# Centring moved to another PSUM bank, and the order of all five engines written anew around it

## The chip, the cores and the metric

One core of a Trainium2 chip. The time is device microseconds of one execution; the number given is the median of several runs. The span is the profiled part of one execution.

## The reference

Input x is 8 sequences of 750 tokens with 64 features. Four parts follow each other, all in float32:

```
t    = tanh(tanh(x @ W_in[0] + b) @ W_in[1] + b)
t    = |core| * t * t
t    = tanh(tanh(t @ W_out[1] + b) @ W_out[0] + b)
h    = conv15(t, stride 2)                      # along time: 375 tokens out
n    = layernorm(h)
att  = relu(causal(q @ k.T)) / max(row, 1) @ v @ Wo.T
h2   = h + att
xn   = layernorm(h2)
gate = softmax over the two largest of xn @ gate_w + gate_b   (16 experts)
moe  = sum over experts of gate * (relu(xn @ w1 + b1) @ w2 + b2)
out  = h2 + layernorm(xn + moe) * gamma + beta
```

## The kernel before

The 8 sequences are worked as 4 groups g of 2 (PAIR), the two sequences side by side in the 128 partitions (2 x 64 features). Tokens stand in tiles of 125 (TOK), three per sequence behind the convolution (NR); features by tokens is 128x375.

Every engine runs a list of steps in a fixed order, written out as text in `plan` (L249 to L289) and played by `walk` (L291). A step is named kind, group, number: T is the first four layers and the convolution, A attention and the gates, F the end of a group, S setup, X (on the vector engine only) laying the input out, `gate` the product of an expert's gate with the input (xg), `in` and `out` the two matrices of one expert, b the term of b2. One name stands on several engines: A2.3 on TensorE is a group of matmuls, on ScalarE and VectorE what reads them. Semaphores join them (`Signal`, L29); an engine stops at the first step in its list whose wait is not met.

Steps that the change and the prediction speak of:

- T.0 transposes the input tiles (TensorE) and copies them out of PSUM (VectorE); T.1 to T.4 are the four layers, T.5 is the convolution (20 matmuls, L835) and its copy (ScalarE), T.6 to T.8 the first layernorm. X.0 (`lay`, L633) waits for the input's DMA.
- A.0 transposes the normalised tokens to xn_t, A.1 makes q_t, A.2 and A.3 the logits (into banks a0 and a1, L867), read by ScalarE (relu of the blocks off the diagonal, L437) and VectorE (cap of the diagonal blocks, L695), both into attn. A.4 is attn times tokens, A.5 the output matrix. On VectorE A.5 to A.7 add it and do the second layernorm, with a pow on GpSimd (A.6, L530). A.8 transposes the result to xa_t, A.9 makes the gate's logits, A.9 to A.11 on VectorE find the two largest and the gates, A.12 transposes them (TensorE, L902), copies them to gates_t (ScalarE, L454), and on SP writes them to DRAM and reads them back spread over 64 partitions (gate_all), in 9 chunks of experts: 0, 1, 2-3, 4-5 and so on.
- `gate` e (L771) multiplies xa_t by gate_all of expert e into one of 4 buffers xg, and so waits for the `in` of four experts before. `in` (L934) fills one pair of banks z, in turn z0 and z1; ScalarE's relu (L468) writes hid, one of 3 buffers; `out` (L947) adds up in y over all 16 experts.
- F.0 copies y (half on ScalarE L459, half on VectorE L741) to y_t. F.1 (L913, 12 matmuls) turns it token-major and subtracts the mean in one, into bank z0; F.2 adds xn2 (VectorE L745, cent_F) and squares (ScalarE), F.3 is the variance and the pow, F.4 (three operations, L754 to L760) makes y_out, F.5 stores it.

Because F.1 writes z0, it has to go where that bank is free, behind the relu of the next group's expert 0, and the next group's expert 2 has to wait until VectorE has read it:

```
pe.wait_ge(hid_ready.sem, min(E * (g + 1) + 1, NG * E))      # in F.1
...
if g and e == 2:                                             # in expert_in
    pe.wait_ge(ln_cent["F"].sem, ln_cent["F"].after(g - 1, 1))
```

Attention of group g+2 lies between the experts of group g up to its A.5, and goes on among those of group g+1.

## Time and profile before

| | us |
|---|---|
| median of 3 runs | 194.6 (194.28 to 195.3) |
| profiled execution, its own time | 194.28 |
| its span | 192.1 |
| first expert matmul starts | 71.12 |
| VectorE busy | 112.5 |
| ScalarE busy | 90.3 |
| GpSimd busy | 37.7 |

The difference between the profiled execution's time and its span lies around the span. In the page, PE is TensorE, PEld its weight loads, DVE VectorE, ACT ScalarE, POOL GpSimd, SP SyncE; L12 is line 12 of the kernel. A wait in brackets behind a row is the idle time ahead of it on its engine and what ended it.

### The profile page before, as it was taken

The page shows a single profiled execution, that of the slowest core. Times are in us where ns is not written, and L with a number is a line of the kernel's source. Part 1 is how long each engine was busy: PE and PEld are TensorE (multiplying, and loading weights), DVE is VectorE, ACT ScalarE, POOL GpSimd, SP SyncE. Part 2 cuts the span into 40 slices and gives each one's busy share as a digit, 9 for nine tenths or more (in the row PEclk, how much of TensorE's full clock was granted, in tenths as well). Part 3 has the DMA queues.
Part 4 walks back from the last instruction along what each step waited for, and adds up shares of the span by engine and source line. Part 5 has one row for each costly group of instructions (what it writes and reads, how often), then busy time and mean ns, then how long its engine had stood idle before and what let it go on. Part 6 is the DMA issues. An engine that isn't in the chain of part 4 may idle for free.

```text
span 192.1 us, 3827 instructions
## 1 busy us (share of the span) xinstructions
PE 162.3 (85%) x1474; PEld 92.4 (48%) x1474; DVE 112.5 (59%) x283; ACT 90.3 (47%) x158; POOL 37.7 (20%) x52
## 2 busy tenths in 40 slices
PE   0789599998852989999998999999999988999810
PEld 0455367685731845443455353453754435455410
DVE  0644556638697268867249987467698345572141
ACT  0223356546323137655545636547365662666410
POOL 6553001154331102400002510003032001120030
PEclk9999999999995599999999999999999999999995
DMA  5229445830000279600269720369500589420001
GB/s 157 58 76 206 99 73 136 134 75 2 3 0 0 68 203 243 148 0 3 52 198 235 181 45 7 101 195 246 118 0 13 105 241 247 102 45 0 0 3 40
DMA packets 18781, 18.54 MB, mean 97 GB/s; under 512 B 8898, under 2 KB 15084, under 8 KB 18761
## 3 DMA queue, kind: packets, MB, share of 16 engines
q1 hardware_dynamic: 17778, 17.58, 37.6%
q0 software_dynamic: 272, 0.39, 1.4%
q10 hardware_dynamic: 713, 0.32, 0.6%
q8 instruction: 12, 0.20, 0.5%
q14 instruction: 6, 0.05, 0.1%
HBM read 17.32 MB, written 0.96 MB: 95 GB/s over the span
## 4 chain that ended last, share of the span: by engine, by line
PE 43%; SPq 14%; DMA 13%; issue 13%; POOL 7%; DVE 5%; ACT 1%; POOLq 1%; DVEq 0%; ACTq 0%
PE y L947 14%; PE z L934 14%; DMA w_last<-in_L_ffn_w_dram 6%; SPq L369 5%; SPq L365 3%; PE a L867 3%; SPq L336 3%; DMA out_dram<-y_out 3%; POOL w_s L526 3%; PE z L835 2%; PE a L876 2%; DMA gate_all<-gates_dram 2%; DMA filt_row<-n_L_tok_conv_filter_dram 2%; PE z L913 2%; PE a L897 2%
## 5 line engine op out<-in xcount | busy, mean ns | idle before, releaser
L468 ACT ACTIVATE hid<-z 128x750 f32<-128x750 f32 x64 | 50.7, 796 | 36.7 <-PE z L934 36.3
L947 PE MATMUL y<-hid,w_s 64*64 64x375 f32 x512 | 59.1, 483 | 0.3 <-ACT hid L468 0.3
L934 PE MATMUL z<-xg,w_s 64*64 64x375 f32 x512 | 58.8, 477 | 0.0
L771 DVE TENSOR_TENSOR xg<-xa_t,gate_all 128x375 f32<-128x375 f32 x64 | 35.8, 584 | 19.8 <-PE z L934 11.0
L934 PEld LDWEIGHTS z<-xg,w_s 64*64 64x64 f32 x512 | 22.5, 132 | 19.1 <-issue 15.5
L947 PEld LDWEIGHTS y<-hid,w_s 64*64 64x64 f32 x512 | 19.9, 131 | 19.5 <-ACT hid L468 9.4
L530 POOL TENSOR_TENSOR stat_A<-stat_A,minus_half 125x6 f32<-125x6 f32 x4 | 5.8, 1460 | 51.6 <-DVE stat_A L592 51.5
L530 POOL TENSOR_TENSOR stat_F<-stat_F,minus_half 125x6 f32<-125x6 f32 x4 | 6.0, 1503 | 41.4 <-DVE stat_F L592 41.4
L695 DVE SCALAR_TENSOR_TENSOR attn<-a,causal_cap 125x125 f32<-125x125 f32 (+1 forms) x16 | 5.3, 351 | 13.0 <-PE a L867 12.5
L530 POOL TENSOR_TENSOR stat_T<-stat_T,minus_half 125x6 f32<-125x6 f32 x4 | 5.7, 1431 | 36.4 <-DVE stat_T L592 36.4
L637 DVE COPY x_in<-x_raw 125x384 f32<-125x384 f32 x8 | 4.0, 546 | 10.6 <-DMA x_raw<-in_x_dram 10.6
L818 PE MATMUL z<-buf_b,w_tok 128*128 128x375 f32 x24 | 10.2, 551 | 0.0
L835 PEld LDWEIGHTS z<-buf_a,conv_w 125*125 125x125 f32 x60 | 8.9, 234 | 1.8 <-issue 1.6
L835 PE MATMUL z<-buf_a,conv_w 125*125 125x128 f32 x60 | 9.3, 323 | 0.0
L913 PE MATMUL z<-centring,y_t 128*125 128x128 f32 x48 | 6.2, 279 | 3.1 <-DVE y_t L741 2.6
L407 ACT ACTIVATE buf_a<-z,vec_cols 128x375 f32<-128x375 f32 x12 | 6.5, 570 | 4.3 <-PE z L818 4.1
L867 PE MATMUL a<-q_t,xn_t 64*125 64x375 f32 (+2 forms) x48 | 7.9, 436 | 0.4 <-ACT gates_t L454 0.4
L806 PE MATMUL z<-ident,x_in 125*128 125x125 f32 x18 | 3.7, 368 | 5.2 <-DVE x_in L637 5.2
L913 PEld LDWEIGHTS z<-centring,y_t 128*125 128x125 f32 x48 | 5.5, 187 | 5.2 <-issue 2.8
L437 ACT ACTIVATE attn<-a 125x250 f32<-125x250 f32 (+1 forms) x16 | 5.0, 328 | 3.8 <-PE a L867 3.0
L876 PE MATMUL a<-attn,xn 125*64 125x375 f32 (+2 forms) x48 | 6.0, 382 | 0.9 <-DVE attn L695 0.9
L818 PE MATMUL z<-buf_a,w_tok 128*128 128x375 f32 x12 | 5.7, 608 | 1.0 <-DVE buf_a L644 1.0
(138 smaller groups left out, 201.8 us busy)
## 6 DMA issues: line engine op xcount, KB each, us to landing
gate_all<-gates_dram SPq DMA_DIRECT2D x56, 187.5 KB, 4.2
gate_all<-gates_dram SPq DMA_DIRECT2D x16, 93.8 KB, 2.8
w_s<-in_L_ffn_w_dram SPq DMA_DIRECT2D x2, 504.0 KB
w_last<-in_L_ffn_w_dram SPq DMA_DIRECT2D x2, 504.0 KB
x_raw<-in_x_dram SPq DMA_DIRECT2D x4, 187.5 KB
out_dram<-y_out SPq DMA_DIRECT2D x8, 93.8 KB
w_s<-in_L_ffn_w_dram SPq DMA_DIRECT2D x1, 512.0 KB, 11.0
x_raw<-in_x_dram SPq DMA_DIRECT2D x3, 168.0 KB
```

Of the source, the lines that this page charges most:

```text
L369: sp.dma_start(w1_s[last], b1.unsqueeze(0)).then_inc(ld_w1, 16)
L407: act.activation(dst[:, halves[h]], banks[h][:, 0:HT], ACT.Tanh, bias=bias).then_inc(said.sem, 1)
L468: act.activation(hid[:, n % HID], z_pair[e % 2][:, :, 0:TO], ACT.Relu).then_inc(hid_ready.sem, 1)
L530: nc.gpsimd.tensor_tensor(stat[k][:, 2, :], stat[k][:, 1, :], minus_half[:], ALU.pow).then_inc(ln_rstd[k].sem, 1)
L771: nc.vector.tensor_tensor(xg[:, n % XG], xa_t[g % 2][:], gate_all[:, e], ALU.mult).then_inc(xg_ready.sem, 1)
L818: mm(banks[h][:, 0:HT], w_tok[:, (0, 1, 3)[s - 1], :], src[g][:, halves[h]], start=True, stop=True).then_inc(said.sem, 1)
L835: ins = mm(banks[0][0:TOK, r * P:(r + 1) * P], conv_w[:, c - 2 * r + 1, :], by_tile(buf_a[g])[:, c, :], start=c == cs[0], stop=c == cs[-1])
L867: ins = mm((a0, a1)[b][0:TOK, at:at + (NR - m) * TOK], xn1_t[f, m * TOK:(m + 1) * TOK], q_t[f, m * TOK:TO], start=True, stop=True)
L876: ins = mm(a0[b * D:(b + 1) * D, m * TOK:TO], xn1[g][:, PAIR * m + b, :], attn[:, b, at[m]:at[m] + (NR - m) * TOK], start=m == 0, stop=m = ...
L913: ins = mm(z[0][0][0:TOK, r * P:(r + 1) * P], y_t[:, h, r * TOK:(r + 1) * TOK], centring[:], start=h == 0, stop=h == 1)
L934: ins = mm(z[e % 2][b][q, 0:TO], w1_s[f, e, q], xg[f, n % XG], start=True, stop=True)
L947: ins = mm(y[h][b * D:(b + 1) * D, 0:TO], w2_s[q, e, :], hid[q, (E * g + e) % HID, b], start=e == 0, stop=e == E - 1)
```

## The change

F.1 writes bank a1 of attention instead of z0. It no longer waits for the relu of the next group's expert 0 but for the copy gates_t of the next group (the last reader of a1), and A(g+2).2, the next writer of a1, waits for VectorE's F(g).2. The wait ahead of expert 2 goes away. VectorE reads a1 in F.2. All five lists in `plan` are written anew: the same steps, in another order. 

```diff
--- before.py
+++ after.py
@@ -248,44 +248,44 @@
 
         plan = {
             "tensor": """
-                T0.0 T0.1 T1.0 S0.8 S0.1 T0.2 S0.2 T2.0 T0.3 T0.4 T1.1 T2.1 T1.2 T0.5 T2.2 T1.3 T3.0 T1.4 T2.3 A0.0
-                T3.1 A0.1 T2.4 A0.2 T1.5 A0.3 T3.2 A0.4 A0.5 T3.3 T2.5 T3.4 A0.8 A0.9 A1.0 A1.1 A0.12 A1.2 T3.5
-                A1.3 A1.4 in0.0 A1.5 in0.1 out0.0 in0.2 out0.1 in0.3 out0.2 in0.4 out0.3 in0.5 b0.0 in0.6 out0.4
+                T0.0 T0.1 T1.0 S0.8 S0.1 T0.2 S0.2 T2.0 T0.3 T0.4 T1.1 T2.1 T1.2 T2.2 T0.5 T1.3 T3.0 T2.3 T1.4 T2.4
+                A0.0 A0.1 T3.1 A0.2 T1.5 A0.3 A0.4 T3.2 A0.5 T2.5 T3.3 A0.8 A0.9 A1.0 T3.4 A1.1 A0.12 A1.2 A1.3
+                T3.5 A1.4 in0.0 in0.1 A1.5 out0.0 in0.2 out0.1 in0.3 out0.2 in0.4 out0.3 b0.0 in0.5 out0.4 in0.6
                 A1.8 out0.5 in0.7 A1.9 A2.0 out0.6 in0.8 A2.1 out0.7 in0.9 out0.8 in0.10 out0.9 in0.11 out0.10
-                A1.12 in0.12 A2.2 out0.11 in0.13 A2.3 out0.12 in0.14 A2.4 out0.13 in0.15 A2.5 out0.14 in1.0 out0.15
-                in1.1 F0.1 out1.0 out1.1 in1.2 in1.3 A2.8 out1.2 in1.4 A3.0 out1.3 A2.9 A3.1 b1.0 in1.5 out1.4
-                in1.6 out1.5 in1.7 out1.6 in1.8 out1.7 A2.12 in1.9 A3.2 out1.8 in1.10 A3.3 out1.9 in1.11 A3.4
-                out1.10 in1.12 A3.5 out1.11 in1.13 out1.12 in1.14 out1.13 in1.15 out1.14 in2.0 out1.15 in2.1 A3.8
-                F1.1 A3.9 out2.0 in2.2 out2.1 in2.3 out2.2 in2.4 out2.3 in2.5 b2.0 in2.6 out2.4 in2.7 out2.5 A3.12
-                out2.6 in2.8 out2.7 in2.9 out2.8 in2.10 out2.9 in2.11 out2.10 in2.12 out2.11 in2.13 out2.12 in2.14
-                out2.13 in2.15 out2.14 in3.0 out2.15 in3.1 F2.1 out3.0 out3.1 in3.2 in3.3 out3.2 in3.4 out3.3 in3.5
+                A1.12 in0.12 out0.11 in0.13 out0.12 in0.14 out0.13 in0.15 out0.14 out0.15 F0.1 in1.0 in1.1 A2.2
+                out1.0 in1.2 out1.1 A2.3 out1.2 in1.3 A2.4 out1.3 in1.4 A2.5 b1.0 in1.5 out1.4 in1.6 out1.5 in1.7
+                out1.6 in1.8 out1.7 in1.9 out1.8 A2.8 in1.10 out1.9 A2.9 A3.0 out1.10 in1.11 A3.1 in1.12 out1.11
+                in1.13 out1.12 in1.14 out1.13 in1.15 out1.14 A2.12 out1.15 F1.1 A3.2 A3.3 A3.4 in2.0 in2.1 A3.5
+                out2.0 in2.2 out2.1 in2.3 out2.2 in2.4 out2.3 in2.5 b2.0 in2.6 out2.4 A3.8 out2.5 in2.7 A3.9 out2.6
+                in2.8 out2.7 in2.9 out2.8 in2.10 out2.9 in2.11 out2.10 in2.12 out2.11 in2.13 A3.12 out2.12 in2.14
+                out2.13 in2.15 out2.14 out2.15 F2.1 in3.0 in3.1 out3.0 in3.2 out3.1 in3.3 out3.2 in3.4 out3.3 in3.5
                 b3.0 in3.6 out3.4 in3.7 out3.5 in3.8 out3.6 in3.9 out3.7 in3.10 out3.8 in3.11 out3.9 in3.12 out3.10
                 in3.13 out3.11 in3.14 out3.12 in3.15 out3.13 out3.14 out3.15 F3.1""",
             "scalar": """
-                S0.0 T0.1 T0.2 T0.3 T1.1 T0.4 T2.1 T1.2 T0.5 T2.2 T0.6 T1.3 A0.0 T2.3 T1.4 A0.1 T3.1 A0.2 T1.5 A0.3
-                T3.2 A0.4 T1.6 T2.4 A0.5 T3.3 T2.5 A0.8 A1.0 A1.1 T2.6 A0.10 T3.4 A0.12 A1.2 T3.5 A1.3 A1.4 T3.6
-                in0.0 in0.1 in0.2 A1.5 in0.3 in0.4 in0.5 in0.6 A1.8 in0.7 A2.0 in0.8 A2.1 in0.9 A1.10 in0.10 in0.11
-                A1.12 in0.12 A2.2 in0.13 A2.3 in0.14 A2.4 in0.15 in1.0 F0.0 A2.5 in1.1 F0.2 in1.2 in1.3 A2.8 in1.4
-                A3.0 A3.1 in1.5 in1.6 A2.10 in1.7 in1.8 A2.12 in1.9 A3.2 in1.10 A3.3 in1.11 A3.4 in1.12 in1.13 A3.5
-                in1.14 in1.15 in2.0 F1.0 in2.1 A3.8 F1.2 in2.2 in2.3 in2.4 A3.10 in2.5 in2.6 in2.7 A3.12 in2.8
-                in2.9 in2.10 in2.11 in2.12 in2.13 in2.14 in2.15 in3.0 F2.0 in3.1 F2.2 in3.2 in3.3 in3.4 in3.5 in3.6
+                S0.0 T0.1 T0.2 T0.3 T1.1 T0.4 T2.1 T1.2 T2.2 T0.5 T1.3 T0.6 T2.3 A0.0 T1.4 A0.1 T3.1 A0.2 T1.5 A0.3
+                A0.4 T1.6 T2.4 T3.2 A0.5 T2.5 T3.3 A0.8 A1.0 T2.6 A1.1 A0.10 A0.12 T3.4 A1.2 A1.3 T3.5 A1.4 in0.0
+                in0.1 T3.6 in0.2 A1.5 in0.3 in0.4 in0.5 in0.6 A1.8 in0.7 A2.0 in0.8 A2.1 in0.9 A1.10 in0.10 in0.11
+                A1.12 in0.12 in0.13 in0.14 in0.15 F0.0 in1.0 F0.2 in1.1 A2.2 in1.2 A2.3 in1.3 A2.4 in1.4 in1.5 A2.5
+                in1.6 in1.7 in1.8 in1.9 A2.8 in1.10 A3.0 in1.11 A3.1 in1.12 in1.13 A2.10 in1.14 in1.15 A2.12 F1.0
+                F1.2 A3.2 A3.3 A3.4 in2.0 in2.1 in2.2 A3.5 in2.3 in2.4 in2.5 in2.6 A3.8 in2.7 in2.8 in2.9 in2.10
+                A3.10 in2.11 in2.12 in2.13 A3.12 in2.14 in2.15 F2.0 F2.2 in3.0 in3.1 in3.2 in3.3 in3.4 in3.5 in3.6
                 in3.7 in3.8 in3.9 in3.10 in3.11 in3.12 in3.13 in3.14 in3.15 F3.0 F3.2""",
             "vector": """
-                X0.0 T0.0 X1.0 T1.0 S0.8 S0.1 X2.0 T0.2 X3.0 S0.2 T2.0 T0.4 S0.5 T1.2 T0.6 T0.7 T2.2 T3.0 T0.8 T1.4
-                S0.6 T2.4 A0.2 A0.3 T1.6 T3.2 A0.5 T1.7 A0.6 A0.7 T3.4 T1.8 A0.9 T2.6 A0.10 A0.11 T2.7 A1.2 T2.8
-                A1.3 T3.6 gate0.0 gate0.1 gate0.2 gate0.3 A1.5 T3.7 gate0.4 gate0.5 A1.6 gate0.6 gate0.7 gate0.8
-                T3.8 A1.7 gate0.9 gate0.10 gate0.11 A1.9 gate0.12 A1.10 gate0.13 A1.11 gate0.14 gate0.15 A2.2 A2.3
-                gate1.0 gate1.1 gate1.2 A2.5 F0.0 gate1.3 gate1.4 A2.6 F0.2 gate1.5 F0.3 A2.7 gate1.6 F0.4 gate1.7
-                gate1.8 A2.9 A2.10 gate1.9 A2.11 gate1.10 gate1.11 gate1.12 gate1.13 A3.2 gate1.14 A3.3 gate1.15
-                gate2.0 A3.5 gate2.1 gate2.2 A3.6 gate2.3 gate2.4 A3.7 F1.0 gate2.5 F1.2 A3.9 gate2.6 A3.10 gate2.7
-                F1.3 gate2.8 A3.11 gate2.9 F1.4 gate2.10 gate2.11 gate2.12 gate2.13 gate2.14 gate2.15 gate3.0
-                gate3.1 gate3.2 gate3.3 gate3.4 F2.0 gate3.5 F2.2 F2.3 gate3.6 gate3.7 F2.4 gate3.8 gate3.9
+                X0.0 T0.0 X1.0 T1.0 S0.8 S0.1 X2.0 T0.2 S0.2 T2.0 T0.4 X3.0 S0.5 T1.2 T2.2 T0.6 T0.7 T3.0 T0.8 T1.4
+                S0.6 T2.4 A0.2 A0.3 T1.6 A0.5 T1.7 A0.6 T3.2 A0.7 T1.8 T2.6 A0.9 T3.4 A0.10 T2.7 A0.11 T2.8 A1.2
+                A1.3 gate0.0 gate0.1 gate0.2 T3.6 gate0.3 A1.5 gate0.4 T3.7 A1.6 gate0.5 gate0.6 gate0.7 A1.7
+                gate0.8 gate0.9 T3.8 gate0.10 gate0.11 A1.9 gate0.12 A1.10 gate0.13 A1.11 gate0.14 gate0.15 F0.0
+                gate1.0 gate1.1 gate1.2 F0.2 gate1.3 gate1.4 gate1.5 A2.2 F0.3 gate1.6 A2.3 F0.4 gate1.7 gate1.8
+                A2.5 gate1.9 gate1.10 A2.6 gate1.11 gate1.12 A2.7 gate1.13 gate1.14 A2.9 gate1.15 A2.10 A2.11 F1.0
+                F1.2 F1.3 A3.2 F1.4 A3.3 gate2.0 gate2.1 gate2.2 gate2.3 gate2.4 gate2.5 A3.5 gate2.6 gate2.7 A3.6
+                gate2.8 gate2.9 A3.7 gate2.10 gate2.11 A3.9 gate2.12 A3.10 gate2.13 gate2.14 A3.11 gate2.15 F2.0
+                F2.2 gate3.0 F2.3 gate3.1 gate3.2 gate3.3 F2.4 gate3.4 gate3.5 gate3.6 gate3.7 gate3.8 gate3.9
                 gate3.10 gate3.11 gate3.12 gate3.13 gate3.14 gate3.15 F3.0 F3.2 F3.3 F3.4""",
             "gpsimd": """
-                T0.7 S0.10 S0.11 S0.12 S0.13 A0.6 T1.7 F0.0 T2.7 T3.7 A1.6 A2.6 F0.3 F1.0 A3.6 F1.3 F2.0 F2.3 F3.0
+                T0.7 S0.10 S0.11 S0.12 S0.13 A0.6 T1.7 F0.0 T2.7 A1.6 T3.7 F0.3 F1.0 A2.6 F1.3 F2.0 A3.6 F2.3 F3.0
                 F3.3""",
             "sync": """
-                A0.12 A1.12 F0.5 A2.12 A3.12 F1.5 F2.5 F3.5""",
+                A0.12 A1.12 F0.5 A2.12 F1.5 A3.12 F2.5 F3.5""",
         }
 
         def walk(engine, stages):
@@ -742,7 +742,7 @@
                 elif s == 2:
                     dve.wait_ge(y_turned.sem, y_turned.after(g, 1))
 
-                    nc.vector.tensor_tensor(cent["F"][:].rearrange("p j d -> p (j d)"), z[0][0][0:TOK, 0:NJ * D],
+                    nc.vector.tensor_tensor(cent["F"][:].rearrange("p j d -> p (j d)"), a1[0:TOK, 0:NJ * D],
                                             xn2[g % 3][:].rearrange("p j d -> p (j d)"),
                                             ALU.add).then_inc(ln_cent["F"].sem, 1)
                 elif s == 3:
@@ -858,6 +858,8 @@
                         pe.wait_ge(qt_ready.sem, qt_ready.after(g, 1))
                         if g:
                             pe.wait_ge(gates_t_ready.sem, gates_t_ready.after(g - 1, 1))
+                        if g >= 2:
+                            pe.wait_ge(ln_cent["F"].sem, ln_cent["F"].after(g - 2, 1))
                     else:
                         pe.wait_ge(off_ready.sem, off_ready.after(g, PAIR))
                         pe.wait_ge(diag_ready.sem, diag_ready.after(g, PAIR))
@@ -906,11 +908,11 @@
                 if s == 1:
                     if g == 0:
                         pe.wait_ge(centring_ready, 1)
-                    pe.wait_ge(hid_ready.sem, min(E * (g + 1) + 1, NG * E))
+                    pe.wait_ge(gates_t_ready.sem, gates_t_ready.after(min(g + 1, NG - 1), 1))
                     pe.wait_ge(yt_ready.sem, yt_ready.after(g, 2))
                     for r in range(NR):
                         for h in range(2):
-                            ins = mm(z[0][0][0:TOK, r * P:(r + 1) * P], y_t[:, h, r * TOK:(r + 1) * TOK], centring[:],
+                            ins = mm(a1[0:TOK, r * P:(r + 1) * P], y_t[:, h, r * TOK:(r + 1) * TOK], centring[:],
                                      start=h == 0, stop=h == 1)
                     ins.then_inc(y_turned.sem, 1)
 
@@ -922,8 +924,6 @@
                     pe.wait_ge(hres_ready.sem, hres_ready.after(NG - 1, 1))
                 if n >= 2:
                     pe.wait_ge(hid_ready.sem, n - 1)
-                if g and e == 2:
-                    pe.wait_ge(ln_cent["F"].sem, ln_cent["F"].after(g - 1, 1))
                 if g == 0 and e % PIECE == 0:
                     pe.wait_ge(w1_ready, e // PIECE + 1)
                 pe.wait_ge(xg_ready.sem, n + 1)
```

## Rows read from the trace of the kernel before

**Rows 1.** The page: busy time by engine, and PE in the 40 slices of 4.8 us.

```profile
PE 162.3 (85%) x1474; PEld 92.4 (48%) x1474; DVE 112.5 (59%) x283; ACT 90.3 (47%) x158; POOL 37.7 (20%) x52
...
PE   0789599998852989999998999999999988999810
...
```

**Rows 2.** Waits of PE, 70 to 182 us: total, times, longest.

```profile
PE z L913 <- DVE y_t L741: 2.6, 3, 1.1
...
PE z L913 <- ACT hid L468: 0.5, 1, 0.5
PE y L947 <- ACT hid L468: 0.3, 1, 0.3
```

**Rows 3.** Chain of waits, start, us: two expert steps; then timeline, expert steps, last centring, last relu.

```profile
99.63 0.79 PE y L947 x8
100.42 0.63 PE z L934 x8
...
100.24 0.81 PE L934 MATMUL z<-xg,w_s 64*64 64x375 f32 x8
...
178.47 0.51 PE L934 MATMUL z<-xg,w_s 64*64 64x375 f32 x2
...
181.62 1.55 PE L913 MATMUL z<-centring,y_t 128*125 128x128 f32 x12 [0.75 <-DVE y_t L741]
...
179.10 0.80 ACT L468 ACTIVATE hid<-z 128x750 f32<-128x750 f32 x1 [0.46 <-PE z L934]
```

**Rows 4.** Timeline of DVE and POOL behind the last centring.

```profile
183.21 0.56 DVE L745 TENSOR_TENSOR cent_F<-z,xn 125x384 f32<-125x384 f32 x1 [1.73 <-PE z L913]
184.36 0.55 DVE L591 TENSOR_REDUCE stat_F<-csq_F 125x6 f32<-125x384 f32 x1 [0.59 <-ACT csq_F L392]
...
186.87 0.56 DVE L756 TENSOR_TENSOR yn<-scaled,stat_F 125x384 f32<-125x384 f32 x1 [1.29 <-POOL stat_F L530]
...
185.19 1.57 POOL L530 TENSOR_TENSOR stat_F<-stat_F,minus_half 125x6 f32<-125x6 f32 x1 [16.04 <-DVE stat_F L592]
```

**Rows 5.** Timeline: gates_t copies (ACT), and gate multiplies that wait for chunks (DVE).

```profile
90.68 0.26 ACT L454 COPY gates_t<-a 96x125 f32<-96x125 f32 x1
...
96.83 0.55 DVE L771 TENSOR_TENSOR xg<-xa_t,gate_all 128x375 f32<-128x375 f32 x1 [1.52 <-DMA gate_all<-gates_dram]
98.39 0.55 DVE L771 TENSOR_TENSOR xg<-xa_t,gate_all 128x375 f32<-128x375 f32 x1 [1.01 <-DMA gate_all<-gates_dram]
...
145.19 0.26 ACT L454 COPY gates_t<-a 96x125 f32<-96x125 f32 x1
...
152.51 0.55 DVE L771 TENSOR_TENSOR xg<-xa_t,gate_all 128x375 f32<-128x375 f32 x1 [1.55 <-DMA gate_all<-gates_dram]
```

**Rows 6.** Timeline of DVE and PE: the caps, and the matmuls that wait for them.

```profile
92.31 0.70 DVE L695 SCALAR_TENSOR_TENSOR attn<-a,causal_cap 125x125 f32<-125x125 f32 x2 [1.62 <-PE a L867]
...
69.61 1.49 PE L876 MATMUL a<-attn,xn 125*64 125x375 f32 x12 [0.94 <-DVE attn L695]
```

**Rows 7.** Timeline of DVE and PE in the head: X3.0, T2.1 and A0.5.

```profile
21.27 1.01 DVE L637 COPY x_in<-x_raw 125x384 f32<-125x384 f32 x2 [3.40 <-DMA x_raw<-in_x_dram]
...
24.48 1.53 PE L818 MATMUL y<-buf_a,w_tok 128*128 128x375 f32 x4 [2.56 <-DVE buf_a L644]
...
46.55 0.92 PE L882 MATMUL a<-w_vo,u_t 128*125 128x128 f32 x6 [0.57 <-ACT u_t L441]
```

**Rows 8.** Timeline of PE, T1.5 and from A0.12; then a window (us, PE to POOL busy, clock, DMA).

```profile
39.81 2.45 PE L835 MATMUL z<-buf_a,conv_w 125*125 125x128 f32 x20
...
60.90 0.44 PE L902 MATMUL a<-ident,gates 125*96 125x125 f32 x1 [3.86 <-DVE gates L735]
61.78 1.62 PE L867 MATMUL a<-q_t,xn_t 64*125 64x375 f32 x4 [0.44 <-ACT gates_t L454]
63.33 4.51 PE L835 MATMUL z<-buf_a,conv_w 125*125 125x128 f32 x20
...
57.00:58.00 1.00, 0.04 (x1) 0.00 (x0) 0.93 (x4) 0.79 (x2) 0.00 (x0) 0.67 0.00 0
```


## The prediction

> **What bounds the kernel now.** Start with the totals: TensorE is busy 85% of the span, the other engines 20 to 59%, and the slices put its gaps before 70 us and behind 182 us [rows 1]. The waits of TensorE between 70 and 182 us say how little is left in the middle: 2.6 us behind the copies of y, 0.5 and 0.3 us behind a relu [rows 2]. Of the 2.6 us, 0.75 comes at the last F3.1, so the three borders between groups cost 0.76, 0.48 and 1.11 + 0.34 = 2.7 us. So from the first expert step to F3.1 TensorE sets the time, and a reordering can give there 2.7 us at most, while every gap it opens is paid in full. Ahead of that, the head (0 to 71 us) is where an order can give something.
>
> **The middle: same work, other waits.** The change removes no matmul and adds none; the number of switches between 64-wide expert tiles and the others goes from 21 to 20, at 0.79 against 0.63 us for the expert step behind one [rows 3]: 0.2 us, nothing. What changes is how far attention runs ahead. Before, A(g+2).2 to .5 lay inside the experts of group g, so gates(g+2) were out long before the border. Now centring (F.1) uses bank a1, and A(g+2).2 waits until the vector engine has read it. All of attention for group 2 lies in group 1, and A3.2 to A3.4 stand bare between F1.1 and in2.0. I walk each border with the durations of the rows, t = 0 at the end of TensorE's transpose A(g+1).12.
>
> The common prices. A step's modelled end lies 0.18 us behind the point where the next can start (0.81 against 0.63), and the relu ends 0.92 behind that modelled end (178.98 to 179.90), so `out` can read it 1.1 us behind its `in`; with out.14 alone between in.15 and out.15 only 0.63 is covered, and 0.5 us are idle [rows 3]. Then both copies of y: last matmul to F.1 is 0.75 us behind the modelled end with nothing queued ahead, 0.93 with the 0.18 [rows 3]. The last F3.1 shows the whole chain behind a centring: 1.15 us from the start of cent_F to the reduce, with the square between them, 0.83 from there to the pow, 1.57 of pow, and two operations of 0.56 [rows 4].
> Gates: from the end of the copy gates_t to the first multiply there pass 90.94 to 96.83 = 5.9 us for group 1 and 145.45 to 152.51 = 7.1 us for group 3, and the next chunk comes 1.6 us later [rows 5]. Before, the vector engine was four experts ahead of TensorE when it waited there.
>
> Border 1 (A1.12 ... F0.1 in1.0 in1.1 A2.2). Nine expert steps, 0.79 + 8 x 0.63 = 5.8, are cover; with 0.5 and 0.93, F0.1 runs from 7.25 to 8.8. Gates have come at 0.3 + 5.9 = 6.2, so in1.0 and in1.1 don't wait. gate1.2 stands ahead of F0.2 in the vector queue and needs the third chunk (0.3 for the copy + 5.9 + 2 x 1.56 = 9.3), so F0.2 ends at 10.45 and A2.2 starts at 10.5 rather than 10.2. Idle 0.5 + 0.93 + 0.3 = 1.7 against 0.76: **+1.0 us**. If A2.3 also waits, because gate1.4 and gate1.5 (fourth chunk) stand ahead of A2.2 on the vector queue, it is +2.
>
> Border 2 (A2.12 out1.15 F1.1 A3.2 A3.3 A3.4 in2.0). out1.15 waits 0.3 (A2.12 covers 0.24 of the relu) and ends at 1.1, F1.1 runs from 2.0 to 3.6 (idle 0.9). A3.2 waits for F1.2 on the vector engine, 0.56 us and two semaphores: 4.3 (idle 0.7), and ends at 5.1. The vector engine must first do F1.3 behind the square, until 5.5 us, then two caps of 0.35 us each with ACT's relus between them, so A3.3 goes from 6.4 to 7.2 (idle 1.25) [rows 4, 6]. Ahead of the caps of A3.3 stands F1.4, which needs the pow (5.6 to 7.2): it ends at 8.3, the caps at 9.0, A3.4 starts at 9.1 (idle 1.9) and takes 1.4. in2.0 comes at 10.5; gates were there at 6.4 to 7.6 and add nothing. Idle 0.3 + 0.9 + 0.7 + 1.25 + 1.9 = 5.0 against 0.5: **+4.5 us**. Ends: 2.5, if F1.4 falls wholly into other gaps, to 6, if gates take the 7.1 us and more for each chunk.
>
> Border 3 (A3.12 out2.12 ... out2.15 F2.1 in3.0 in3.1). The copy gates_t stands behind the relu of in2.13 and ends near 1.0; cover is 0.79 + 5 x 0.63 = 3.9, with 0.5 and 0.93 F2.1 runs from 5.35 to 6.9. gate3.0 stands behind F2.2 (7.5) and needs gates at 1.0 + 5.9 to 7.1: in3.0 starts at 8.1 to 8.6 (idle 1.2 to 1.7). gate3.1 stands behind F2.3, which needs the square, and in3.1 idles 0.7 to 1.1; in3.4 idles 0.4 to 0.6 behind F2.4. With 0.5 and 0.93 that is 3.7 to 4.8 against 1.45; I take **+3.0 us**, ends 2.2 and 3.4.
> The wait of in(g+1).2 for F.2 that goes away was covered by out.0 and out.1 and isn't among the waits [rows 2]: nothing.
> SP takes the store F1.5 ahead of A3.12, which spares the vector engine a wait for that store ahead of y_out; no wait of TensorE comes from it in [rows 2]: nothing. Sum of the middle: +8.5 us.
>
> **The head.** X3.0 stands ahead of S0.2, T2.0 and T0.4 on the vector queue, and waits 3.4 us for its DMA; T2.0's copies out of PSUM stand behind it, and TensorE idles 2.56 us for them ahead of T2.1 [rows 7]. X3.0 now stands behind T0.4. T2.0's copies are then done before T1.1 is through on TensorE (24.48 - 2.56 = 21.9), and T2.1 starts behind it: 2.56 us gained. Of this, A0.1 directly behind A0.0 gives back 0.6, and A0.4 directly behind A0.3 0.9 (the row of A1.4, whose matmuls wait 0.94 for the caps) [rows 6, 7]; T3.2 between A0.4 and A0.5 saves the 0.57 that A0.5 waited. A0.5 comes 1.6 us earlier. From xa to the gates the vector queue now also holds T3.4 (two adds, 2 x 0.56 at most) and T2.7 (reduce and scale, 0.83) and loses T2.6 (reduce and subtract, 1.1): 0.8 later, so that A0.12 comes some 0.8 earlier. TensorE stands idle 3.86 us before it, and the clock falls to half (1.2 GHz) in it: 0.67 over 57 to 58 us puts the fall at 57.3. T3.5 then takes 4.51 us, T1.5 took 2.45 for the same 20 matmuls [rows 8]. In the new order A1.3 waits for two caps and runs at half clock (0.8 + 0.8), but A1.4 no longer waits 0.94, and the end of T3.5 falls behind the return of the clock, an estimate of 1.4 of its 2.06 us: 0.7 saved. Head: **-1.5 us**; ends -4.4 (the clock doesn't fall, 2.9 us less) and +1.5 (T1.3 or T0.6 late behind the reordered queues, eating the 2.56).
>
> Sum: the profiled run took 194.3 us, 2.2 of it outside the span, and lies 0.3 under the median. 194.3 - 1.5 + 8.5 = **201.3 us**.
>
> **Rivals.** (a) The clock falls at border 2 too: TensorE works 3.2 of 8 us there. For it speaks that the clock fell at 57.3 at the end of a slice (52.8 to 57.6) with half of its time busy, when the long idle stretch had only begun; against it that the 2.56 us idle ahead of 24.5, between dense matmuls, brought no fall (T2.1's four matmuls took 1.53 us) [rows 1, 7, 8]. Price as in the head, T3.5 and A1.2 together: (4.51 - 2.45) + 1.62 / 2 = 2.9 us, so 204.2.
> The Trainium skill says in TensorE: Matmul & The Clock Gate, What's actually happening, that the throttled state is the default and that activity releases it. By that rule border 2, with gaps in every step, would fall to 1.2 GHz and give the time of this rival; the trace agrees in the head, at 57.3 us.
> (b) The borders cost half: gates land at the early end, and F.3 and F.4 fit into gaps of the vector engine. For it: that engine is busy 59%. Against: its list is played in order and each wait above is for data. Middle +4.2, 197.0 us.
> (c) Faster: the early T2.0 carries through the whole head, and TensorE, with T3.4 now in the gap before A0.12, keeps its full clock. Price 2.6 + 2.9 = 5.5 us off the head, so it turns the sign where the borders cost less than that; with the 4.2 of (b) 193.0. Against it: the gap before A0.12 stays at 4 us by the walk above.
>
> **How the numbers follow.** Forecast 0.46, (a) 0.29, (b) 0.15, (c) 0.10. Range 197.5 to 205.5: it takes in the forecast's own bounds (2.2 less, 2 more at the borders and those of the head in part) and (a), and leaves out (c) and the lower half of (b). Within 0.5% (1 us) is what this kernel's measurements can't tell from none. Faster takes most of (c), 0.09; same 0.05, from the edges of (b) and (c); slower 0.86.
>
> **What would show it.** In the new trace: TensorE idle between the first expert and F3.1 about 11 us in place of 2.7, some 5 of it around F1.1, with A3.3 and A3.4 waiting for attn; in3.0 and in3.1 behind xg; T2.1 starting near 21.9 and the first expert near 69.6. The forecast is wrong if the gaps around F1.1 are under 2.5 us, if in3.0 finds xg ready, or if the head moves by more than 3 us either way.

## The result, and the profile after

| | before | changed |
|---|---|---|
| median, us | 194.95 (194.28 to 196.2, 4 runs) | 204.98 (203.15 to 208.06, 4 runs) |
| profiled execution, us | 194.28 | 203.51 |
| its span | 192.1 | 201.3 |
| first expert matmul starts | 71.12 | 71.91 |
| last centring (F3.1) starts | 181.62 | 190.87 |

The changed kernel is slower, by a ratio of 1.0476 with a 95% interval of 1.038 to 1.0573; run again beside the last experiments it gave 1.0466 (1.0308 to 1.0625). Some executions of a kernel come out over 1.5% above its fastest (here 208.06): medians and spreads count them, the ratios leave them out. Of the 9.2 us between the spans 0.8 lie ahead of the first expert and 8.5 between it and F3.1.

The page of the changed kernel: busy time, and PE and its granted clock in 40 slices of 5.0 us.

```profile
PE 163.8 (81%) x1474; PEld 94.4 (47%) x1474; DVE 112.6 (56%) x283; ACT 91.1 (45%) x158; POOL 37.7 (19%) x52
...
PE   0776999887634999999799999857999976999820
...
PEclk9998899999997599999999999996999999999995
```

The count of matmuls is that of [rows 1] and every engine's busy time is nearly the same; only PE's grew, by 1.5 us. There are new dips in the PE row at 130 and 165 us, at borders 2 and 3, and behind the first of them a slice of the clock at 6 tenths. The waits of PE between 70 and 188 us answer [rows 2]:

```profile
PE a L915 <- DVE y_t L741: 2.3, 3, 0.8
PE a L878 <- DVE attn L695: 1.9, 1, 1.9
PE z L934 <- DVE xg L771: 1.7, 2, 1.2
PE a L869 <- DVE cent_F L745: 1.0, 2, 0.7
PE a L869 <- ACT attn L437: 1.0, 1, 1.0
PE y L947 <- ACT hid L468: 0.7, 2, 0.3
```

8.6 us, where the kernel before had 2.7. All are waits that the walk over the borders named; the last line is out0.15 and out2.15 behind a relu, 0.34 us each. Timeline of PE at border 2:

```profile
128.66 0.86 PE L947 MATMUL y<-hid,w_s 64*64 64x375 f32 x8
130.29 1.54 PE L915 MATMUL a<-centring,y_t 128*125 128x128 f32 x12 [0.76 <-DVE y_t L741]
132.57 0.90 PE L869 MATMUL a<-q_t,xn_t 64*125 64x375 f32 x4 [0.74 <-DVE cent_F L745]
134.43 0.91 PE L869 MATMUL a<-q_t,xn_t 64*125 64x250 f32 x8 [0.95 <-ACT attn L437]
137.23 2.34 PE L878 MATMUL a<-attn,xn 125*64 125x375 f32 x12 [1.89 <-DVE attn L695]
139.50 2.27 PE L934 MATMUL z<-xg,w_s 64*64 64x375 f32 x16
```

The reader is to see four waits in a row, 4.3 us, in a stretch with 3.3 us of work, and behind the last of them matmuls at half speed: A3.4 takes 2.34 us where A1.4 took 1.49 [rows 6]. Timeline of DVE in the same stretch:

```profile
131.87 0.56 DVE L745 TENSOR_TENSOR cent_F<-a,xn 125x384 f32<-125x384 f32 x1 [1.73 <-PE a L915]
133.02 0.55 DVE L591 TENSOR_REDUCE stat_F<-csq_F 125x6 f32<-125x384 f32 x1 [0.59 <-ACT csq_F L392]
133.60 0.17 DVE L592 TENSOR_SCALAR stat_F<-stat_F 125x6 f32<-125x6 f32 x1
133.68 0.53 DVE L695 SCALAR_TENSOR_TENSOR attn<-a,causal_cap 125x125 f32<-125x125 f32 x2
134.12 0.55 DVE L754 TENSOR_TENSOR scaled<-cent_F,gamma_b 125x384 f32<-125x384 f32 x1
135.28 0.56 DVE L756 TENSOR_TENSOR yn<-scaled,stat_F 125x384 f32<-125x384 f32 x1 [0.60 <-POOL stat_F L530]
135.87 0.56 DVE L760 TENSOR_TENSOR y_out<-yn,h_beta 125x384 f32<-125x384 f32 x1
136.35 0.73 DVE L695 SCALAR_TENSOR_TENSOR attn<-a,causal_cap 125x250 f32<-125x250 f32 x2
```

VectorE's part of what A3.3 and A3.4 wait for stands here in one list: F1.2, F1.3, the caps of A3.2, F1.4 with its wait for the pow, the caps of A3.3. ScalarE plays its part beside it, the square of F1.2 ahead of the relus.

### The profile page after: what moved, and what is told of

It reads as the page before. It is cut to its first block, busy times and chain, and to the rows that moved or that the text cites. A ratio compares the mean times of both kernels' runs of the same rounds, so it can differ in the third digit from the quotient of the medians.

```text
span 201.3 us, 3828 instructions
## 1 busy us (share of the span) xinstructions
PE 163.8 (81%) x1474; PEld 94.4 (47%) x1474; DVE 112.6 (56%) x283; ACT 91.1 (45%) x158; POOL 37.7 (19%) x52
## 4 chain that ended last, share of the span: by engine, by line
PE 39%; issue 15%; SPq 13%; DMA 12%; DVE 8%; POOL 8%; ACT 1%; POOLq 1%; DVEq 0%; ACTq 0%
PE z L934 13%; PE y L947 13%; DMA w_last<-in_L_ffn_w_dram 5%; SPq L369 5%; DMA gate_all<-gates_dram 3%; SPq L365 3%; SPq L336 3%; POOL w_s L526 3%; PE a L878 3%; PE a L869 2%; DMA filt_row<-n_L_tok_conv_filter_dram 2%; PE z L835 2%; DMA gates_dram<-gates_t 1%; PE a L884 1%; PE a L899 1%
## 5 line engine op out<-in xcount | busy, mean ns | idle before, releaser
L934 PE MATMUL z<-xg,w_s 64*64 64x375 f32 x512 | 59.8, 485 | 1.7 <-DVE xg L771 1.7
L771 DVE TENSOR_TENSOR xg<-xa_t,gate_all 128x375 f32<-128x375 f32 x64 | 35.1, 566 | 19.9 <-PE z L934 11.4
L934 PEld LDWEIGHTS z<-xg,w_s 64*64 64x64 f32 x512 | 23.4, 135 | 20.8 <-issue 15.7
L741 DVE COPY y_t<-y 128x375 f32<-128x375 f32 x4 | 2.2, 549 | 20.3 <-PE y L947 20.3
L869 PE MATMUL a<-q_t,xn_t 64*125 64x375 f32 (+2 forms) x48 | 8.7, 470 | 3.3 <-DVE cent_F L745 1.0
L878 PE MATMUL a<-attn,xn 125*64 125x375 f32 (+2 forms) x48 | 6.8, 423 | 2.8 <-DVE attn L695 2.8
L915 PE MATMUL a<-centring,y_t 128*125 128x128 f32 x48 | 6.2, 279 | 3.0 <-DVE y_t L741 3.0
L835 PEld LDWEIGHTS z<-buf_a,conv_w 125*125 125x125 f32 x60 | 8.1, 216 | 1.0 <-issue 0.8
L835 PE MATMUL z<-buf_a,conv_w 125*125 125x128 f32 x60 | 8.5, 304 | 0.0
L869 PEld LDWEIGHTS a<-q_t,xn_t 64*125 64x125 f32 x48 | 4.8, 215 | 7.4 <-ACT attn L437 4.1
L915 PEld LDWEIGHTS a<-centring,y_t 128*125 128x125 f32 x48 | 5.5, 187 | 5.5 <-issue 5.5
```

The source lines that it names most:

```text
L771: nc.vector.tensor_tensor(xg[:, n % XG], xa_t[g % 2][:], gate_all[:, e], ALU.mult).then_inc(xg_ready.sem, 1)
L835: ins = mm(banks[0][0:TOK, r * P:(r + 1) * P], conv_w[:, c - 2 * r + 1, :], by_tile(buf_a[g])[:, c, :], start=c == cs[0], stop=c == cs[-1])
L869: ins = mm((a0, a1)[b][0:TOK, at:at + (NR - m) * TOK], xn1_t[f, m * TOK:(m + 1) * TOK], q_t[f, m * TOK:TO], start=True, stop=True)
L878: ins = mm(a0[b * D:(b + 1) * D, m * TOK:TO], xn1[g][:, PAIR * m + b, :], attn[:, b, at[m]:at[m] + (NR - m) * TOK], start=m == 0, stop=m = ...
L915: ins = mm(a1[0:TOK, r * P:(r + 1) * P], y_t[:, h, r * TOK:(r + 1) * TOK], centring[:], start=h == 0, stop=h == 1)
L934: ins = mm(z[e % 2][b][q, 0:TO], w1_s[f, e, q], xg[f, n % XG], start=True, stop=True)
```

## The experiments

Each experiment changes the step lists (names as above) or a few lines. The matmuls of F.1 and the first `out` of group 2 (out2.0) bound border 2 in the table at the end of this section.

**Which part of the order.** e1_head has the new order up to the experts of group 0 and the old kernel behind it:

```diff
- tensor, scalar, vector, gpsimd: lists of before up to out0.5, A1.12, gate0.15, A1.6
+ the lists of the changed kernel up to there; the rest and F.1's bank as before
```

> The new order up to the experts of group 0, with the old order behind it and centring in z0 as before. Theory 1 (the loss lies in the middle, the head lost only what its first expert shows, 71.9 against 71.1 us): 0 to +1.5 us against before, 194.5 to 196.5. Rival (the head is what the reordering was good for, and the changed kernel's head only had a bad clock phase): 2 to 3 us faster than before, near 192. Rival (the head is worth more of the loss than its first expert shows, since it hands group 0 over later on other engines): +3 or more.

e2_middle is the other half, and has the changed code of F.1:

```diff
- tensor, scalar, vector, gpsimd: lists of the changed kernel up to the same steps
+ the lists of before up to there; the rest, and bank a1, as in the changed kernel
```

> The old order up to the experts of group 0, and the new order with centring in bank a1 behind it. Theory 1: the whole of the middle, 8.4 us between first expert and last centring in the profiles, so 203 to 204 and the first expert at about 71. Rival (head and middle share the loss evenly): under 200.

e1_head gave 195.61 us, ratio 0.9989 (0.9941 to 1.0036); e2_middle 204.4, ratio 1.0469 (1.0376 to 1.0563). The whole loss is in the middle, and the new head is worth nothing within 0.6%.

**The bank or the order.** e9_z keeps the new order and puts centring back into z0:

```diff
-                        if g >= 2:
-                            pe.wait_ge(ln_cent["F"].sem, ln_cent["F"].after(g - 2, 1))
...
-                    pe.wait_ge(gates_t_ready.sem, gates_t_ready.after(min(g + 1, NG - 1), 1))
+                    pe.wait_ge(hid_ready.sem, E * (g + 1))
...
-                            ins = mm(a1[0:TOK, r * P:(r + 1) * P], ...
+                            ins = mm(z[0][0][0:TOK, r * P:(r + 1) * P], ...
...
+                if g and e == 0:
+                    pe.wait_ge(ln_cent["F"].sem, ln_cent["F"].after(g - 1, 1))
```

> The new order with centring still in bank z0: F.1 waits for the relu of its own group's expert 15, in(g+1).0 waits for F.2, and A(g+2).2 and F.1 lose the waits that bank a1 needed. Theory 1 (the order is what costs, the bank only fixes where A(g+2).2 can stand): border 2 is 0.5 to 0.7 us shorter, since A3.2 follows F1.1 at once, borders 1 and 3 are as long or 0.3 longer by the wait of in.0 for cent_F; in all within 1 us of the changed kernel. Rival (the bank and its waits are the loss): back to within 2 us of the kernel before.

205.99 us, ratio 1.0574 (1.0452 to 1.0695), which the interval doesn't tell from the 1.0466 of the changed kernel beside it. The bank and its waits aren't the loss. Even the half microsecond that I expected at border 2 didn't come, as the timeline of PE in e9_z shows:

```profile
131.37 1.55 PE L913 MATMUL z<-centring,y_t 128*125 128x128 f32 x12 [0.76 <-DVE y_t L741]
132.85 0.90 PE L867 MATMUL a<-q_t,xn_t 64*125 64x375 f32 x4
135.52 0.91 PE L867 MATMUL a<-q_t,xn_t 64*125 64x250 f32 x8 [1.77 <-ACT attn L437]
138.32 2.77 PE L876 MATMUL a<-attn,xn 125*64 125x375 f32 x12 [1.89 <-DVE attn L695]
```

A3.2 follows F1.1 at once, and A3.3 starts 4.15 us behind the start of F1.1 (135.52 - 131.37), with the bank's wait 4.14 (134.43 - 130.29). F1.2 and F1.3 stand ahead of the caps on VectorE, and the square ahead of the relus on ScalarE, either way. What the bank does is to force an order: in the lists of the kernel before A3.2 stands ahead of F1.1 on TensorE, and with a1 it would wait for F1.2, which waits for F1.1. Whether bank a1 with the old lists changed only as far as that asks would cost less wasn't tried.

**F1.4 between the caps.** e3_f14 is the changed kernel with one step moved:

```diff
- vector: ... A3.2 F1.4 A3.3 gate2.0 gate2.1 ...
+ vector: ... A3.2 A3.3 gate2.0 F1.4 gate2.1 ...
```

> The changed kernel with one step moved: VectorE does F1.4 behind gate2.0, no longer between the caps of A3.2 and A3.3. Theory 1: F1.4's three operations and the pow in front of them are what A3.4 waits 1.9 us for; the wait falls to about 0.9 us (the caps alone) and in2.0 comes 1.0 to 1.9 us earlier; if the clock then doesn't fall at 137.7 us either, 1.7 us more: 1 to 3.6 us faster than the changed kernel's 203.5 to 205. Rival (gates of group 2 were about to be the next wait): in2.0 waits for xg instead and nothing is gained.

205.56 us, ratio 1.0538 (1.0456 to 1.062): nothing gained. The timeline of PE says why:

```profile
134.46 0.96 PE L875 MATMUL a<-q_t,xn_t 64*125 64x250 f32 x8 [0.96 <-ACT attn L443]
136.34 2.77 PE L884 MATMUL a<-attn,xn 125*64 125x375 f32 x12 [0.93 <-DVE attn L701]
139.04 2.78 PE L940 MATMUL z<-xg,w_s 64*64 64x375 f32 x16
```

One of the windows (stretch, us, busy of PE, PEld, DVE, ACT and POOL, granted clock, DMA share, GB/s) shows the clock:

```profile
134.00:136.00 2.00, 0.96 (x8) 0.68 (x8) 0.78 (x3) 0.75 (x3) 1.20 (x1) 0.80 0.92 188
```

The wait fell from 1.89 to 0.93 us, as forecast. But the clock was at half already from 135.2 (0.80 over 134 to 136), 2.5 us earlier than in the changed kernel's profile (0.93 over 136 to 138 puts it at 137.7), so A3.4 and the two experts took 5.4 us and not 4.5. F1.1 to out2.0 is 12.4 us against 12.3.

The moved step isn't what brought the fall forward. At 135.2 us A3.3 was still running (134.46 to 135.42), so the wait that was shortened had not begun. And in three other profiles whose order at border 2 is that of the changed kernel (after_again, e2_middle, e7_border3) the clock falls 4.6 to 5.3 us behind the start of F1.1, as in e3 (4.9); the 7.4 us of the changed kernel's own profile are the exception. There border 2 takes 12.8 to 13.1 us, so e3 won 0.4 to 0.7 us of the 0.95; part of the rest went into matmuls that now ran wholly at half clock (5.4 us for A3.4 and the two experts, against 5.0 to 5.3).

**The clock at border 2.** e5_fill adds matmuls whose results nobody uses to the changed kernel; e6_f14_fill does it in three places on top of e3:

```diff
                     ins.then_inc(logit_done.sem, 1)
+                    if g == 3 and s == 3:          # e5: 12 calls; e6: 6, behind A3.2 too, and 4 behind F1.1
+                        for r in range(12):
+                            mm(z[1][0][0:TOK, 0:P], y_t[:, 0, 0:TOK], centring[:], start=True, stop=True)
```

> The changed kernel with 12 matmuls of 128 columns added on TensorE behind A3.3 (0.13 us each, 1.55 in all, results unused), into the wait of 1.89 us ahead of A3.4. Theory 1 (the clock falls at 137.7 us because TensorE idles there, and costs 1.7 us): the clock stays at 2.4 GHz at border 2, A3.4 takes 1.49 instead of 2.34 us and the two experts behind it 1.5 instead of 2.27: 1.5 us faster than the changed kernel, near 203.5 where that has 205. Rival (the slow matmuls have another reason, such as the 0.9 of DMA activity at that point): no gain, or the added matmuls' cost.

> F1.4 behind gate2.0 as before in e3, and TensorE's waits around border 2 filled: 4 such matmuls behind F1.1, 6 behind A3.2, 6 behind A3.3. Theory 1 (moving F1.4 did take the wait of A3.4 from 1.89 to 0.93 us, and an earlier fall of the clock took it back): 2.5 us faster than the changed kernel, about 202 to 202.5, and in2.0 near 137.8 with 1.5 us for the two experts. Rival (the gates' DMA is the real end of border 2): in2.0 or in2.1 wait for xg, at most 1.5 us gained.

My size was wrong in both: each call is two instructions in the trace, so e5's fill took 4.43 us in a gap of 1.89. e5 took 205.92 us (before 195.87 beside it; its two lower executions 203.07 and 204.6). Its clock fell at 135.35 us, before the fill began (135.58), and came back during it: A3.4 behind the fill runs in 1.49 us. e6_f14_fill, 204.01 us, ratio 1.0451 (1.0374 to 1.0527), shows more in the timeline of PE:

```profile
134.01 0.91 PE L875 MATMUL a<-q_t,xn_t 64*125 64x250 f32 x8
134.85 1.57 PE L880 MATMUL z<-centring,y_t 128*125 128x128 f32 x12
136.35 1.49 PE L887 MATMUL a<-attn,xn 125*64 125x375 f32 x12
137.77 1.52 PE L946 MATMUL z<-xg,w_s 64*64 64x375 f32 x16
```

The clock stays at 2.4 GHz, and F1.1 to out2.0 takes 10.7 us instead of 12.3, although 4.2 us of useless work were added. DMA activity, the rival named ahead of e5, isn't the reason. The same window in e6_f14_fill, where the clock stays, and in e7_border3 (below), where it falls at 135.1 us with less DMA:

```profile
134.00:136.00 2.00, 2.00 (x19) 1.83 (x19) 1.04 (x3) 0.55 (x2) 0.21 (x1) 1.00 0.88 220
```

```profile
134.00:136.00 2.00, 1.21 (x8) 0.83 (x8) 1.40 (x4) 0.59 (x3) 1.32 (x1) 0.77 0.68 203
```

In the two kernels with all three waits filled (e6 and e11 below) the clock never falls at border 2; in the seven other profiles with the new order there it always does. TensorE's idle time is what lowers it, and added matmuls hold it.

**Border 3.** e7_border3:

```diff
- tensor: ... out2.11 in2.13 A3.12 ...      scalar: ... in2.12 in2.13 A3.12 ...
+ tensor: ... out2.11 A3.12 in2.13 ...      scalar: ... in2.12 A3.12 in2.13 ...
- vector: ... F2.0 F2.2 gate3.0 F2.3 gate3.1 gate3.2 ...
+ vector: ... F2.0 gate3.0 gate3.1 F2.2 F2.3 gate3.2 ...
```

> The changed kernel with border 3 reordered: A3.12 one expert step earlier on TensorE and ScalarE, and on VectorE gate3.0 and gate3.1 ahead of F2.2 and F2.3. Theory 1 (in3.0 and in3.1 wait 1.20 and 0.49 us for the vector queue and the gates' way over DRAM, which starts late since A3.12's copy stands behind in2.13's relu): the copy ends 1.3 us earlier, in3.0 waits under 0.2 us, 1.2 to 1.7 us faster than the changed kernel. Rival (the transfer's landing moves less than its start): 0.5 us.

203.53 us, ratio 1.0437 (1.0345 to 1.053), which the interval doesn't tell from the changed kernel. The waits of in3.0 and in3.1 for xg are gone, but out3.0 then waits 0.74 us, since the relu of in3.0 stands behind F2.2's square on ScalarE. F2.1 to b3.0 takes 9.2 us against 9.8, 0.6 won: the rival's size, but by a profile each, where the same code differs by more (table below).

**All repairs together.** e11_repaired: e3 and e7, on ScalarE F2.2 behind in3.0, on VectorE F2.3 behind gate3.3, and fills that fit (2, 3 and 3 calls, 0.6 and 0.9 us).

```diff
+ vector: ... A3.2 A3.3 gate2.0 F1.4 ...   F2.0 gate3.0 gate3.1 F2.2 gate3.2 gate3.3 F2.3 F2.4 ...
+ scalar: ... in2.12 A3.12 in2.13 in2.14 in2.15 F2.0 in3.0 F2.2 ...
```

> The changed kernel with its borders mended: F1.4 behind gate2.0; 2 added matmul calls behind F1.1 and 3 each behind A3.2 and A3.3 (two instructions each, 0.5 and 0.8 us, as long as the waits there); A3.12 one expert step earlier; gate3.0 and gate3.1 ahead of F2.2 on VectorE, gate3.2 and gate3.3 ahead of F2.3, and the relu of in3.0 ahead of F2.2's square on ScalarE. Theory 1: 2.5 to 3 us at border 2 (0.95 of wait, 1.7 of clock) and 1.2 to 1.5 at border 3: 4 us faster than the changed kernel. Rival (clock falls in spite of the fill, or in3.2 then waits for its chunk): under 2.5.

202.29 us, ratio 1.0403 (1.0314 to 1.0492), against 1.0466 (1.0308 to 1.0625) of the changed kernel beside it: some 1.2 us by the ratios, the rival's "under 2.5", and the intervals overlap. In the traces border 2 gave 2.1 us, or 2.7 against after_again. At border 3 the wait only moved on to in3.4, timeline of PE:

```profile
167.56 0.86 PE L959 MATMUL y<-hid,w_s 64*64 64x375 f32 x8 [0.22 <-ACT hid L474]
...
172.67 0.86 PE L946 MATMUL z<-xg,w_s 64*64 64x375 f32 x8 [1.73 <-DVE xg L777]
```

The timeline of DVE there:

```profile
170.91 0.56 DVE L762 TENSOR_TENSOR yn<-scaled,stat_F 125x384 f32<-125x384 f32 x1 [1.28 <-POOL stat_F L536]
...
171.98 1.81 DVE L777 TENSOR_TENSOR xg<-xa_t,gate_all 128x375 f32<-128x375 f32 x2
```

gate3.4 stands behind F2.4, which waits for the pow, and by moving F2.3 back I had made that later: the size that I had expected at border 3 was lost by my own edit. Moving F2.4 as well wasn't tried. Between first expert and F3.1 this kernel still needs 118.0 us where the kernel before has 110.5.

> The changed kernel once more, on the chip of the three others, as what they are compared with: 203 to 206 us, its fall of the clock at border 2 again near 137 us.

It gave 205.07 us. The clock fell near 137 us again, at 136.4, but F1.1 started later here, so that is 4.9 us behind its start where it was 7.4; A3.4 and the two experts took 5.1 us. From the timelines and the windows, in us: from the start of F1.1 to the start of out2.0; from the start of F1.1 to the fall of the clock; from the start of A3.4 to the end of the two experts; and from F2.1 to b3.0.

| | border 2 | clock falls | A3.4, in2.0, in2.1 | border 3 |
|---|---|---|---|---|
| changed kernel | 12.3 | 7.4 | 4.5 | 9.8 |
| after_again | 12.9 | 4.9 | 5.1 | 10.1 |
| e2_middle | 13.1 | 5.3 | 5.3 | 10.9 |
| e9_z | 13.2 | 5.6 | 5.4 | 11.3 |
| e3_f14 | 12.4 | 4.9 | 5.4 | 11.0 |
| e5_fill | 13.1 | 4.8 | 2.8 | 9.8 |
| e6_f14_fill | 10.7 | never | 2.9 | 10.9 |
| e7_border3 | 12.8 | 4.6 | 5.0 | 9.2 |
| e11_repaired | 10.2 | never | 3.4 (0.3 of it a wait) | 10.3 |

Border 3 has the same code in the changed kernel, after_again, e2, e3, e5 and e6, and yet differs by 1.2 us. In e3 the two multiplies of the fourth chunk wait 1.3 us for their DMA, until 174.22, 12.9 us behind the end of the copy gates_t (161.34); in the changed kernel they run at 172.61, 11.4 us behind it, without a wait.

**The head of the kernel before.** e4_x3 moves X3.0 alone:

```diff
- vector: X0.0 T0.0 X1.0 T1.0 S0.8 S0.1 X2.0 T0.2 X3.0 S0.2 T2.0 T0.4 S0.5 ...
+ vector: X0.0 T0.0 X1.0 T1.0 S0.8 S0.1 X2.0 T0.2 S0.2 T2.0 T0.4 X3.0 S0.5 ...
```

> The kernel before, with one step moved: VectorE lays out X3.0 behind T0.4. Theory 1 (the chain from A0.5 over the pow and the choice of the gates to A0.12 decides when the first expert starts, and TensorE's other work in the head is slack up to it): T2.1 starts 2.5 us earlier and up to 2.5 us of it reach A0.5, since that chain hangs on TensorE's order; then first expert 0.5 to 2.5 us earlier and 192.5 to 194. Rival (the earlier work only lengthens a later wait): under 0.5 us.

193.06 us, ratio 0.9921 (0.9869 to 0.9974): faster than both kernels. Timeline of PE, which answers [rows 7, 8]:

```profile
22.26 1.43 PE L824 MATMUL y<-buf_a,w_tok 128*128 128x375 f32 x4
...
44.22 0.92 PE L888 MATMUL a<-w_vo,u_t 128*125 128x128 f32 x6 [0.57 <-ACT u_t L447]
...
59.41 0.44 PE L908 MATMUL a<-ident,gates 125*96 125x125 f32 x1 [2.85 <-DVE gates L741]
```

T2.1 starts 2.2 us earlier, A0.5 2.3, A0.12 1.5, and the first expert 2.7 (68.39), 1.2 of it since the clock came back during T3.5 (3.27 us for 4.51). This is one execution: in e8 and e10 below, with the same code up to there, T0.3 ran at half clock, and T2.1 starts only 0.1 and 0.2 us earlier than before, A0.5 0.2 and 0.3. The ratio, over ten executions, is the measure. e8_x3_fill and e10_x3_fill9 then fill the wait ahead of A0.12:

```diff
                 elif s == 12:
+                    if g == 0:
+                        pe.wait_ge(hres_ready.sem, hres_ready.after(1, 1))
+                        for _ in range(18):                      # e10: 9
+                            mm(z[0][0][:, 0:P], centring[:], centring[:], start=True, stop=True)
                     pe.wait_ge(gates_made.sem, gates_made.after(g, 1))
```

> The kernel before with X3.0 behind T0.4 as in e4, and 18 matmuls of 128 columns (0.12 to 0.13 us each, 2.3 us in all, results unused) on TensorE in its wait ahead of A0.12. Theory 1 (the fall of the clock in that wait doubles A1.2 and T3.5 and costs 2.9 us): the clock stays up there, and the first expert comes 2 to 3 us earlier than in e4: 190 to 191.5 us. Rival (the first expert would then wait for gates over DRAM, which land about 6 us behind A0.12): 0 to 1 us, with a wait of in0.0 for xg in the trace.

> As e8, with 9 added matmul calls in place of 18 (each is two instructions in the trace, 0.13 us each: 2.4 us in all, as long as the wait). Theory 1 (the clock stayed up in e8 and A0.12 to the first expert took 7.3 instead of 9.0 us, but the added work was 5.8 us long and pushed A0.12 back by 2.9): A0.12 near 59.4, first expert near 66.7, 1.5 us faster than e4: 191 to 192 us, ratio 0.982 to 0.985. Rival (the shorter fill lets the clock fall after all): the time of e4.

193.78 us, ratio 0.9905 (0.986 to 0.995), and 193.04, ratio 0.9919 (0.9873 to 0.9964): neither is faster than e4. In e8 the fill was too long, 36 instructions and 5.81 us, and A0.12 comes 9.5 us behind A0.8 where e4 and e10 have 7.9. Timeline of PE in e10:

```profile
60.60 0.31 PE L914 MATMUL a<-ident,gates 125*96 125x125 f32 x1 [1.88 <-DVE gates L741]
61.35 0.90 PE L875 MATMUL a<-q_t,xn_t 64*125 64x375 f32 x4 [0.44 <-ACT gates_t L460]
62.18 2.45 PE L841 MATMUL z<-buf_a,conv_w 125*125 125x128 f32 x20
...
67.92 0.86 PE L944 MATMUL z<-xg,w_s 64*64 64x375 f32 x8
```

And of DVE behind it:

```profile
68.22 0.55 DVE L777 TENSOR_TENSOR xg<-xa_t,gate_all 128x375 f32<-128x375 f32 x1 [0.45 <-DMA gate_all<-gates_dram]
70.25 1.01 DVE L777 TENSOR_TENSOR xg<-xa_t,gate_all 128x375 f32<-128x375 f32 x2 [1.48 <-DMA gate_all<-gates_dram]
```

The clock stays up: T3.5 takes 2.45 us, in e8 too, instead of 4.51 in the kernel before and 3.27 in e4, and A0.12 to the first expert 7.3 us instead of 9.0 in e4. The first centring then comes 34.6 us behind the first expert instead of 32.4 in e4. TensorE never waits for xg there. The chunk of gate0.2 lands late, 9.7 us behind A0.12 (10.2 in e4), and what stands behind gate0.2 on VectorE is late with it: TensorE waits 0.79 us for a relu behind a late square, 0.70 for xa, and F0.1 1.53 instead of 1.12. That is the rival's size, reached through gate0.2 and not by a wait of in0.0 as I had put it.

## Why the prediction came out as it did

The time lies in the range, 3.7 us above the forecast and 0.8 above rival (a), and the loss came where it was put, at the borders. But the head has the wrong sign, and that the middle's size was met is in part luck: the clock, left to a rival, made up for terms that were too high. The profiled execution lies 2.2 us above the forecast, which is the head's miss (2.3). The other 1.5 us are between that execution and the median; other profiles of the same order spend 0.5 to 0.9 us more at border 2 and up to 1.1 more at border 3. Of the signs named ahead, TensorE's idle time between first expert and F3.1 came out at 8.6 us, 10.6 with 0.18 for each of the eleven waits (forecast 11), while T2.1 (23.36 for 21.9) and the first expert (71.91 for 69.6) missed.

- **Border 2, right.** Waits of 0.76, 0.74, 0.95 and 1.89 us, each with the 0.18 of a modelled end, make 5.1; the walk had 0.3 + 0.9 + 0.7 + 1.25 + 1.9 = 5.05, put as 5.0. Only out1.15 didn't wait.
- **Border 1, right.** 0.34, 0.76 and 0.29, with 0.18 each 1.9 instead of 1.7, and the fourth chunk cost nothing.
- **Border 3, too high by 0.2 to 1.3.** 0.34, 0.76, 1.20 and 0.49, with 0.18 each 3.5, against 3.7 to 4.8: in3.4 found xg ready. In other executions of the same code up to 1.2 us more come from the chunks, so this size has no single value.
- **The middle as a whole, right by luck in part.** +8.5 us between first expert and F3.1, forecast +8.5. But 1.6 of that is the clock (A3.4 and the two experts 4.47 us, 2.84 in e5 at full clock), which the forecast left to rival (a), at 2.9. Without it the three borders and small terms made 6.9: the terms of the sum took the 0.18 for the changed kernel and not for the waits of before, and border 3 was too high.
- **Rival (a), right as a mechanism.** The clock fell at 137.7 us and cost 1.6 us, not 2.9, as it was low until 141.1 and not for 10 us as in the head before (57.3 to 67.6). In after_again, e2 and e7 it fell earlier and cost 2.1 to 2.5 us by the same comparison. It should have been the likeliest case: the stretch had gaps in every step, and the row that spoke against it (2.56 us idle ahead of 24.5) was a single gap between dense matmuls.
  The Trainium skill says in TensorE: Matmul & The Clock Gate, What's actually happening, that the throttled state is the default and that activity releases it. The traces agree: with the waits idle, 1.2 GHz from 137.7 us; with the waits filled, 2.4 GHz all through (e6_f14_fill).
- **The head, wrong.** Forecast -1.5; measured first expert 0.8 later, and e1_head at a ratio of 0.9989. It had three terms.
  The early part, 1.6 us, held where T0.3 ran at full clock: in e7_border3, which has the new head, A0.5 starts at 44.84, 1.7 us earlier than before. In the changed kernel's profile T0.3 ran slow (last section), and 0.4 is left (46.17).
  The stretch from xa to the gates was to grow by 0.8 and grew by 1.4: from A0.8 to A0.12 on TensorE it takes 9.3 us (52.77 to 62.07) against 7.9 before (forecast 8.7). My walk of VectorE's list there was wrong twice, and the two errors cancel: I had added T3.4, which stood in that stretch before too, and subtracted T2.6, which doesn't leave it. The only new step is T2.7 (0.7 us). The step that I had at nothing is T1.8: it now waits 0.20 us for the second pow and takes 1.34 us, together 0.8 more. VectorE before (T3.4, T1.8) and in the changed kernel (T1.8, T3.4, T2.7):

```profile
53.34 1.01 DVE L659 TENSOR_TENSOR buf_b<-z,bias_last 125x384 f32<-125x384 f32 x2
54.28 0.71 DVE L597 TENSOR_TENSOR xn<-cent_T,stat_T 125x384 f32<-125x384 f32 x1
```

```profile
53.37 1.34 DVE L597 TENSOR_TENSOR xn<-cent_T,stat_T 125x384 f32<-125x384 f32 x1 [0.20 <-POOL stat_T L530]
...
57.14 1.02 DVE L659 TENSOR_TENSOR buf_b<-z,bias_last 125x384 f32<-125x384 f32 x2
...
59.88 0.55 DVE L591 TENSOR_REDUCE stat_T<-csq_T 125x6 f32<-125x384 f32 x1
```

  Why T1.8 takes longer is open. In the changed kernel it runs beside nearly all of GpSimd's h_beta (53.31 to 54.30), in the kernel before beside its last 0.3 us only; no run takes the two apart.
  The 0.7 that I took off behind A0.12 isn't there at an equal clock: in e7, with 4.58 us for T3.5, A0.12 to the first expert takes 10.9 us against 10.2, since A1.3 now waits 0.88 us and runs at half clock. In the changed kernel's profile the clock came back during T3.5 (3.69 us), and it takes 9.8.
- Rivals (b) and (c) didn't happen. The borders could not shrink by gaps on VectorE, since each wait there was for the next link of one chain.
